# Aggregate stage of a two-layer graph kernel: the comparison in four pieces between the additions, and another split of the weighing

**Profile.** One profiled execution on the slowest core, in us unless ns is written; L12 is line 12 of the kernel. 1 busy time (PEld: TensorE's weight loads), 2 busy tenths in 40 slices (PEclk: granted clock), 3 DMA queues, 4 the chain that ended last, 5 costly groups with the idle time before them and its releaser, 6 DMA issues. The chain is left out here.

```text
span 6667.8 us, 82733 instructions
## 1 busy us (share of the span) xinstructions
PE 5071.3 (76%) x21563; PEld 3826.1 (57%) x21563; DVE 4553.0 (68%) x8352; ACT 3104.1 (47%) x8260; POOL 4024.5 (60%) x4183
## 2 busy tenths in 40 slices
PE   5977777777777787367777767888888888878883
PEld 2445655656665566245555544447777677767773
DVE  5407888888888777788888887994444444444447
ACT  1324444444444444277777763443343344334333
POOL 1117777777777777143333334557777777777773
PEclk9997777777777777699999998998878888888886
DMA  2329999999999999356666642324434433343334
GB/s 69 106 88 331 352 340 331 345 337 339 348 334 337 376 366 368 103 171 199 199 199 199 199 154 83 88 76 107 107 107 108 107 107 107 107 108 107 107 107 125
DMA packets 857534, 1308.71 MB, mean 196 GB/s; under 512 B 87145, under 2 KB 690535, under 8 KB 856787
## 3 DMA queue, kind: packets, MB, share of 16 engines
q0 software_dynamic: 221008, 683.55, 32.1%
q1 hardware_dynamic: 629091, 613.77, 28.5%
q10 hardware_dynamic: 7010, 6.38, 0.3%
HBM read 1031.10 MB, written 272.26 MB: 195 GB/s over the span
## 5 line engine op out<-in xcount | busy, mean ns | idle before, releaser
L645 POOL DMA_INDIRECT s_rows<-kv_rows,other x1664 | 1694.9, 1019 | 507.4 <-issue 463.2
L1340 POOL DMA_INDIRECT t_rows<-xj_rows,other x1664 | 1576.4, 947 | 524.5 <-issue 505.9
L1415 PE MATMUL ps_xsum<-t_rows,t_hot_att 128*128 128x256 f32 x3328 | 1109.1, 492 | 394.9 <-DVE node_tab L1386 386.0
L756 PE MATMUL ps_q<-node_tab,hot 128*128 x3328 | 1149.0, 505 | 0.0
L1415 PEld LDWEIGHTS ps_xsum<-t_rows,t_hot_att 128*128 128x128 f32 x3328 | 772.1, 243 | 544.6 <-issue 410.7
L1027 PE MATMUL ps_sum<-a_terms,a_hot 128*128 128x260 f32 x3328 | 830.0, 392 | 282.7 <-DVE node_tab L1006 185.9
L656 ACT ACTIVATE apart<-apart,minus_p 128x1024 bf16<-128x1024 bf16 x416 | 477.6, 1148 | 1203.8 <-DMA apart<-what_rows 1203.8
L754 PE MATMUL ps_rel<-rel,hot 64*128 64x64 f32 x3328 | 567.0, 322 | 507.1 <-ACT hot L661 478.1
L1386 DVE TENSOR_TENSOR node_tab<-node_tab,ps_xsum 128x256 f32 x1664 | 700.2, 421 | 359.0 <-issue 162.4
L987 ACT ACTIVATE a_terms<-a_terms,score 128x64 f32<-128x64 f32 x3328 | 839.8, 334 | 218.9 <-DMA a_terms<-v_edges 218.8
L754 PEld LDWEIGHTS ps_rel<-rel,hot 64*128 64x128 f32 x3328 | 503.5, 229 | 700.9 <-ACT hot L661 651.8
(11 more groups left out here) (208 smaller groups left out, 5877.7 us busy)
## 6 DMA issues: line engine op xcount, KB each, us to landing
v_edges<-s_rows SPq DMA_DIRECT2D x416, 512.0 KB, 6.7
a_terms<-v_edges SPq DMA_DIRECT2D x416, 512.0 KB, 3.7
apart<-what_rows SPq DMA_DIRECT2D x416, 256.0 KB, 8.4
s_rows<-kv_rows,other POOLq DMA_INDIRECT x1664, 6.0
t_rows<-xj_rows,other POOLq DMA_INDIRECT x1664, 2.8
kv_rows<-kv_out POOLq DMA_DIRECT2D x97, 256.0 KB, 2.3
xj_rows<-n_hx SPq DMA_DIRECT2D x97, 130.0 KB, 2.1
x_in<-in_x SPq DMA_DIRECT2D x97, 128.0 KB, 2.0
```

What stands on the lines that cost most here:

```text
L645: pool.indirect_dma_start(out=rows[g % KV_RING][:, k, :], out_offset=None, in_=t["kv_rows"], in_offset=bass.IndirectOffsetOnAxis(ap=t["oth ...
L756: last = nc.tensor.matmul(ps_q[g % 2][:, k, :], hot[g % 2][:, 0, k, :], t["node_tab"][:, bass.ds(blocks[k] * AW, D)], start=True, stop=True)
L1340: pool.indirect_dma_start(out=rows[g % RING][:, k, :], out_offset=None, in_=t["xj_rows"], in_offset=bass.IndirectOffsetOnAxis(ap=t["other1 ...
L1415: last = nc.tensor.matmul(ps_sum[g % 2][:, k, :], hot_att[g % 2][:, k, :], rows[g % RING][:, k, 0:D], start=True, stop=True)
```

**Old kernel.**

- time, median of 3 runs: 6684.16 us (6678.45 to 6687.76)
- the profiled execution, its own time: 6669.55 us
- its span: 6667.8 us
- aggregate stage, 2870 to 3980 us: VectorE busy: 926.40 us of 1110
- TensorE matmul busy: 830.00 us
- ScalarE busy: 876.07 us
- POOL busy: 437.47 us
- 3200 to 3400 us: DMA: 199 GB/s, share 0.63, granted TensorE clock 1.00

**Computes.**

```python
ex = jnp.exp(scores - seg_max[dst])
denom = jax.ops.segment_sum(ex, dst, num_segments=N)
w = ex / denom[dst]
agg = jax.ops.segment_sum(w[:, :, None] * V[src], dst, num_segments=N)   # N 12500, 4 heads of 64
```

**Modification.** The comparison of a group is made in four instructions of 128 columns, of the one-source form with the local numbers as a per-partition scalar, and each is put ahead of one addition. POOL weighs three of the four steps and ScalarE one. TensorE waits for the addition of the same step two groups back instead of for all four of that group, and signals after each step; the other waits on that signal are counted in steps.

```diff
-ACT_STEPS = 2
+ACT_STEPS = 1
...
-                    sp.wait_ge(summed, g - DEEP + 1)
+                    sp.wait_ge(summed, (g - DEEP + 1) * U)
...
-            def encode(g):
-                if g >= 4:
-                    dve.wait_ge(summed, g - 3)
-                local = t["local0"][:, g * U:(g + 1) * U].unsqueeze(2).broadcast_to([P, U, P])
-                dve.tensor_tensor(hot[g % 4][:, :, :], t["iota"][:, :].unsqueeze(1).broadcast_to([P, U, P]), local, ALU.is_equal)\
-                    .then_inc(hot_ready, 1)
-
-            def add(g):
-                blocks = blocks_of(nc, dve, t["places0"], g)
-                dve.wait_ge(summed, g + 1)
-                for k in range(U):
-                    acc = tab[:, bass.ds(blocks[k] * AW, AW)]
-                    if g * U + k:
-                        dve.wait_ge(added, g * U + k)
-                    dve.tensor_tensor(acc, acc, ps_sum[g % 2][:, k, 0:AW], ALU.add).then_inc(added, 1)
+            def encode(g, k):
+                if k == 0 and g >= 4:
+                    dve.wait_ge(summed, (g - 3) * U)
+                at = g * U + k
+                dve.tensor_scalar(hot[g % 4][:, k, :], t["iota"][:, :], t["local0"][:, at:at + 1], None, ALU.is_equal).then_inc(hot_ready, 1)
+
+            def add(g, k, block):
+                acc = tab[:, bass.ds(block * AW, AW)]
+                dve.wait_ge(summed, g * U + k + 1)
+                if g * U + k:
+                    dve.wait_ge(added, g * U + k)
+                dve.tensor_tensor(acc, acc, ps_sum[g % 2][:, k, 0:AW], ALU.add).then_inc(added, 1)
...
-            for g in range(G):
-                encode(g)
+            for k in range(U):
+                encode(0, k)
+            for g in range(G + LAG):
                 if g >= LAG:
-                    add(g - LAG)
-            for g in range(G - LAG, G):
-                add(g)
+                    blocks = blocks_of(nc, dve, t["places0"], g - LAG)
+                for k in range(U):
+                    if g + 1 < G:
+                        encode(g + 1, k)
+                    if g >= LAG:
+                        add(g - LAG, k, blocks[k])
...
-                pe.wait_ge(hot_ready, g + 1)
+                pe.wait_ge(hot_ready, (g + 1) * U)
                 pe.wait_ge(act_weighed, g + 1)
                 pe.wait_ge(pool_weighed, g + 1)
-                if g >= 2:
-                    pe.wait_ge(added, (g - 1) * U)
                 for k in range(U):
-                    last = nc.tensor.matmul(ps_sum[g % 2][:, k, 0:AW], hot[g % 4][:, k, :], terms[g % DEEP][:, k, :],
-                                            start=True, stop=True)
-                last.then_inc(summed, 1)
+                    if g >= 2:
+                        pe.wait_ge(added, (g - 2) * U + k + 1)
+                    nc.tensor.matmul(ps_sum[g % 2][:, k, 0:AW], hot[g % 4][:, k, :], terms[g % DEEP][:, k, :],
+                                     start=True, stop=True).then_inc(summed, 1)
```

More of the change, by code:

```diff
@@ L978, in _ @@
                 if g >= DEEP:
-                    act.wait_ge(summed, g - DEEP + 1)
+                    act.wait_ge(summed, (g - DEEP + 1) * U)
                 nc.scalar.copy(terms[g % DEEP][:, :, D:AW],
```

**Outcome.** The kernel now needs 4.9% more time.

The changed kernel takes 7008.34 us (median of 8 runs, 6995.71 to 7022.1) against 6680.48 us for the kernel before (8 runs): 1.049 times as long, 95% interval 1.048 to 1.051.

The account below looks back on a forecast made before the run. VectorE was taken to bound the aggregate stage: a group of 2.38 + 1.05 = 3.43 us, taken as 3.38, is 0.74 us more than now, and 416 x 0.74 adds 308 us. Predicted: 6990 us, range 6840 to 7110.

Parts of the forecast that it names:

- VectorE bounds the stage: Aggregate stage: VectorE's four additions and one 128x512 comparison set the pace, 2.64 us a group; ScalarE and TensorE don't bound it.
- The one-source piece would exclude POOL too: Aggregate stage: the new comparison piece (one-source form 0.52 us against 0.69 us) probably uses both ports and excludes POOL.
- POOL's multiply of 768 columns takes 1.4 to 1.55 us: POOL's weighing in the aggregate stage: 768 columns instead of 512, estimated from 0.73 us for 256 and 1.05 us for 512.
- The meeting costs about 1.0 us a group: Aggregate stage: comparison and multiply must meet in every group; POOL's multiply stops VectorE for about 1.05 us per group.
- Without that stop a group would take 2.3 to 2.4 us: VectorE's additions: pieces fall into the dependency wait, a step costs 0.57 to 0.60 us; 0.26 us less a group, 110 us.
- the sum of 3.38 us: Forecast group time in the aggregate stage: 2.38 + 1.05 = 3.43 us, taken as 3.38, 0.74 us more than now.
- The strongest way to the other side: One-source comparison doesn't exclude POOL, VectorE keeps 2.38 us a group, kernel ends at about 6575 us; chance of faster 0.21.

**Why the prediction was right about the outcome, and wrong in two of its sizes.**

The main cause of the 328 us is that POOL's multiply stops a comparison of VectorE that meets it, and that with a comparison piece between every two additions they meet about once in every group: 415 pieces took 1.28 us in the mean instead of 0.28 us. With POOL's multiply left out of the changed kernel it took 6654 us, 354 us less than the 7008 us of the full change. With the multiply kept and the comparison's tensor input moved from SBUF to PSUM it took 6666 us, with the 1.47 us multiply and the pieces side by side and neither stretched. The Trainium skill, SBUF — State Buffer, section "Who interferes with whom", states the rule: a one-source VectorE operation that uses two ports takes the pair shared with GpSimd (the engine called POOL here), and the other engine is fully blocked, while a VectorE instruction with at most one SBUF input outside those modes does not contend. The runs agree with both halves: pieces of up to 1.60 us with the input in SBUF, at most 0.354 us with it in PSUM. The ports themselves stand in no trace.

**VectorE bounds the stage.** Right. VectorE was at 8 tenths and is at 9, TensorE waits for additions 1229 times, and in each run the time changed by about what 416 times the period of its additions did (without the multiply 358 and 354 us, with the input in PSUM 344 and 343 us).

**The one-source piece would exclude POOL too.** Right in what it forecast: the pieces are stopped. The reason given, that the one-source form is the faster one (0.52 against 0.69 us for 512 columns) and so uses both ports, is not shown by it. The 128-column piece takes 0.281 us from SBUF and 0.346 us from PSUM, which fits a faster form that is lost in PSUM, but a slower read from PSUM would look the same.

**POOL's multiply of 768 columns takes 1.4 to 1.55 us.** Right: 1.47 us.

**The meeting costs about 1.0 us a group.** The mechanism was right, and the term too large: it measured 0.86 us, the 3.44 us of a group less the 2.58 us without multiply. The stop itself was sized well: a stretched piece is 1.00 us longer, where about 1.05 us was forecast. But while VectorE stands, the next addition's wait for the one before it passes, and that gives back 0.10 to 0.14 us (the step with the stretched piece is 0.90 us longer, the group 0.86 us), not 0.05. So of the 1.47 us some 0.6 us is hidden in all. With POOL weighing two steps, 1.04 us, the loss was 0.46 us, again 0.6 us less than the multiply. One of the readings that it rested on was loose as well: the stretched comparison of the kernel before was longer by 0.89 us (1.57 less 0.68), and not by about the whole 1.04 us of the multiply.

**Without that stop a group would take 2.3 to 2.4 us.** This step failed. It measured 2.58 us, so the interleaving brings 0.07 us a group, and 28 us in the whole kernel, not 110. The prediction took a step of 0.57 to 0.60 us from additions that each had one wait. The diff gives each addition a second wait, for its own product, and the steps take 0.638 us, even with one comparison per group and nothing between the additions. With that wait once per group, the undisturbed steps of the changed kernel with a single wait took 0.567 us. The diff showed it: a wait ahead of each addition instead of ahead of four. The prediction gave that wait no term.

That the sum of 3.38 us came so close to the measured 3.44 us, and the time within 18 us, is partly luck: the two errors have opposite signs, 0.20 us too little for the group and 0.14 us too much for the meeting. The strongest way to the other side, that the piece would not exclude POOL, gave 6575 us; with the exclusion really taken away the kernels ended at 6654 and 6666 us, 0.4% and 0.3% below the kernel before, so even then the change would have brought a quarter or less of the 110 us that were forecast for it.

**The share of each part.** With the comparison put back into one instruction per group, and the rest of the change kept, the kernel took 6820 us, so with the 3:1 split the four pieces carry 188 us of the 328. With the additions' second wait taken out of that kernel as well it took 6793 us against 6689 us for the kernel before, 1.5% more, and its comparison was 0.94 us instead of 0.69 us in the mean. What is left of the change there is the 3:1 split and TensorE's waits and signals at each step, so the split probably hurts by itself. In the kernel before, the multiply ended 0.76 us before the next comparison came:

```profile
3504.07 1.04 POOL L972 TENSOR_TENSOR a_terms<-a_terms,score 128x512 f32<-128x512 f32 x1 [1.51 <-DMA a_terms<-v_edges]
...
3505.87 0.68 DVE L996 TENSOR_TENSOR a_hot<-iota,keys 128x512 f32<-128x512 f32 x1
```

There 4 of the 416 comparisons were stretched. With the 1.47 us multiply, one comparison and one wait, 255 were. I had expected the longer multiply to find another place in the period, and mostly it did not. POOL starts when its rows land, 3.7 us after their transfer is issued, and that issue waits for a buffer that an earlier group frees; I take it that this ties the multiply to the group, but no run tests it. With POOL weighing two steps and the four pieces kept the kernel took 6848 us. That split with four pieces and a single wait wasn't tried, nor TensorE's step signals taken back alone.

**What to carry to other kernels.**

Before spreading a VectorE comparison or copy over a loop, look where POOL works on SBUF in that loop: here one long piece sat in POOL's pause (4 of 416 were stopped), and four small ones could not (415 stops for 416 multiplies). Each meeting cost POOL's instruction less about 0.6 us. Reading the comparison's tensor input from PSUM took it out of the conflict. And count the waits that stand between two dependent instructions: here the second one was an instruction in the chain, 0.07 us each time.

**What the runs showed of the hardware beyond that.**

- A second wait ahead of an addition with a register address costs 0.07 us (0.566 to 0.638 us from one dependent addition to the next), with the product there 3.8 us or more ahead.
- A one-source piece with its per-partition scalar in SBUF and its tensor input in PSUM is not stopped by POOL and doesn't stop it (at most 0.354 and 1.475 us, 1664 and 416 times).
- What is gained in VectorE's chain can be lost again to POOL: with the second wait gone, the comparison in the one-comparison kernel went from 0.81 to 0.94 us in the mean, and of 88 us that the waits are worth 28 us were left in the medians (39 us in the traces).
